# First feed-forward: expert results written to a row per token and choice, and the down weights loaded ahead of the bias rows

## The edit

In layer 0, the DRAM area has a row for each token and choice (1,250 rows, not 625). The sorted table holds N more for the second choice, so `row` names one of 1,250 rows, and `token` is taken from it by subtracting N where it is the second. The scatters write, without adding, and don't wait for one another; a buffer of `y` is used again when its own write has landed. The copy of x to DRAM is gone. At the end both rows of each token are loaded into memory that held the up weights, GpSimd adds the two, and VectorE adds the sum to x. In both layers the bias rows are placed by DMAs that GpSimd issues before its gathers, so that SyncE goes from its stores straight to the loads of the last three experts.

```diff
@@ -1130,6 +1130,7 @@
         token = sb("token", [128, FTILES], I32)
         row = sb("row", [128, FTILES], I32)
         empty = sb("empty", [128, FTILES], FP32)
+        second = sb("second", [128, FTILES], FP32)
         gate = sb("gate", [128, FTILES], FP32)
         mg2 = sb("mg2", [128, EXP], FP32) if layer == 0 else None
         b1 = sb("b1", [FH, EXP, 2], FP32) if layer == 0 else K.small["b1"]
@@ -1146,12 +1147,14 @@
             "router_loaded", "small_loaded", "pool_ready", "rt_ready", "rt_hi", "rt_lo", "logits_ready", "diff_ready", "exp_ready", "norm_ready",
             "root_ready", "members_ready", "ranked", "hots_ready", "tabled", "experts_ready", "tokens_ready", "rows_ready", "gates_ready",
             "b2_ready", "b2_placed", "stored", "seeded", "down_loaded", "cut_hi", "cut_lo", "set_merged", "set_cut", "set_stored", "turned", "evicted", "up_ready", "relu_ready", "h_ready", "h_hi", "h_lo",
-            "down_ready", "y_ready", "scattered")}
+            "down_ready", "y_ready", "scattered", "choices_added", "x_added")}
         s_down = [K.sem("f%d_down_chunk%d" % (layer, c)) for c in range(DOWNS)]
         gathered = [K.sem("f%d_gathered%d" % (layer, u)) for u in range(XS)]
         s_set = [K.sem("f%d_set%d" % (layer, u)) for u in range(2)]
         summed = [K.sem("f%d_summed%d" % (layer, i)) for i in range(NT)]
-        acc = K.y_dram if layer == 0 else K.out
+        s_wrote = [K.sem("f%d_wrote%d" % (layer, u)) for u in range(YS)]
+        if layer == 0:
+            sums = K.up[:, :, :, :, :].rearrange("q a k e f -> q (a k e f)")[0:P, 0:4 * NT * C].bitcast(FP32).rearrange("p (i a c) -> p i a c", i=NT, a=2)
         pX = psum[:, 0:2, :].bitcast(FP16).rearrange("p b n -> p (b n)")[:, 0:2 * C]
         pU = [psum[0:FH, 2 + b, 0:256].rearrange("p (t n) -> p t n", t=2) for b in range(2)]
         pY = [psum[:, 4 + 2 * b:6 + 2 * b, 0:HC] for b in range(2)]
@@ -1187,10 +1190,8 @@
                         eng.dma_start(w_down[0:FH, a, :, t, :], K.down_dram[:, a, :].rearrange("e (t p c) -> t p e c", t=2, c=C)[t]).then_inc(s["down_loaded"], 16)
             eng.wait_ge(T.s["lo_ready"], NT)
             eng.dma_start(K.xn_dram.rearrange("(i p) c -> p i c", p=P), parts[:, :, :, :].rearrange("p i a c -> p i (a c)")).then_inc(s["stored"], 16)
-            eng.dma_start(acc.rearrange("(i p) c -> p i c", p=P), K.x[:, :, :]).then_inc(s["seeded"], 16)
-            eng.wait_ge(s["b2_ready"], 1)
-            for e in range(EXP):
-                eng.dma_start(w_down[FH:FH + 1, :, e, 1, :], b2p[e:e + 1, :, :]).then_inc(s["b2_placed"], 16)
+            if layer == 1:
+                eng.dma_start(K.out.rearrange("(i p) c -> p i c", p=P), K.x[:, :, :]).then_inc(s["seeded"], 16)
             if layer == 0:
                 for e in range(DOWNS, EXP):
                     eng.wait_ge(s["cut_lo"], e - DOWNS + 1)
@@ -1205,13 +1206,17 @@
                     if e + 2 < EXP:
                         load_set(e + 2)
                 eng.wait_ge(s["set_stored"], 16 * EXP)
-            eng.wait_ge(s["b2_placed"], 16 * EXP)
             eng.wait_ge(s["stored"], 16)
-            eng.wait_ge(s["scattered"], 16 * FTILES)
             if layer == 0:
+                for u in range(YS):
+                    eng.wait_ge(s_wrote[u], 16 * len(range(u, FTILES, YS)))
+                eng.wait_ge(s["up_ready"], FTILES)
+                both = K.y_dram.rearrange("(a n) c -> n a c", a=2)
                 for i in range(NT):
                     for p, q in ((0, 112), (112, P)):
-                        eng.dma_start(K.x[p:q, i, :], acc[i * P + p:i * P + q, :]).then_inc(summed[i], 16)
+                        eng.dma_start(sums[p:q, i, :, :], both[i * P + p:i * P + q, :, :]).then_inc(summed[i], 16)
+            else:
+                eng.wait_ge(s["scattered"], 16 * FTILES)
 
         @block.gpsimd
         def _(eng):
@@ -1223,7 +1228,7 @@
             eng.iota(iota8[:, :], pattern=[[1, EXP]], base=0, channel_multiplier=0, **loose).then_inc(s["pool_ready"], 1)
             eng.iota(steps[:, :], pattern=[[128, FTILES + 1]], base=0, channel_multiplier=0, **loose).then_inc(s["pool_ready"], 1)
             eng.iota(lane[:, :], pattern=[[1, 128]], base=-128, channel_multiplier=0, **loose).then_inc(s["pool_ready"], 1)
-            eng.iota(values[:, :, 0].rearrange("p (a i) -> p a i", a=2), pattern=[[0, 2], [P, NT]], base=1, channel_multiplier=1, **loose).then_inc(s["pool_ready"], 1)
+            eng.iota(values[:, :, 0].rearrange("p (a i) -> p a i", a=2), pattern=[[0 if layer else N, 2], [P, NT]], base=1, channel_multiplier=1, **loose).then_inc(s["pool_ready"], 1)
             eng.memset(hT[:, :, 0, :, :], 1.0).then_inc(s["pool_ready"], 1)
             eng.memset(hT[:, :, 1, :, :], 0.0).then_inc(s["pool_ready"], 1)
             eng.memset(every[:, :], 1.0).then_inc(s["pool_ready"], 1)
@@ -1242,13 +1247,21 @@
 
             def scatter(t):
                 eng.wait_ge(s["y_ready"], t + 1)
+                if layer == 0:
+                    eng.indirect_dma_start(out=K.y_dram, out_offset=bass.IndirectOffsetOnAxis(ap=row[:, t:t + 1], axis=0),
+                                           in_=y[:, t % YS, :], in_offset=None, bounds_check=2 * N - 1, oob_is_err=False
+                                           ).then_inc(s_wrote[t % YS], 16)
+                    return
                 if t == 0:
                     eng.wait_ge(s["seeded"], 16)
                 else:
                     eng.wait_ge(s["scattered"], 16 * t)
-                eng.indirect_dma_start(out=acc, out_offset=bass.IndirectOffsetOnAxis(ap=row[:, t:t + 1], axis=0),
+                eng.indirect_dma_start(out=K.out, out_offset=bass.IndirectOffsetOnAxis(ap=row[:, t:t + 1], axis=0),
                                        in_=y[:, t % YS, :], in_offset=None, bounds_check=N - 1, oob_is_err=False, compute_op=ALU.add
                                        ).then_inc(s["scattered"], 16)
+            eng.wait_ge(s["b2_ready"], 1)
+            for e in range(EXP):
+                eng.dma_start(w_down[FH:FH + 1, :, e, 1, :], b2p[e:e + 1, :, :]).then_inc(s["b2_placed"], 16)
             eng.wait_ge(s["stored"], 16)
             eng.wait_ge(s["tokens_ready"], 1)
             for t in range(XS):
@@ -1258,7 +1271,13 @@
                 if t + XS < FTILES:
                     gather(t + XS)
                 scatter(t)
-            eng.wait_ge(s["scattered"], 16 * FTILES)
+            eng.wait_ge(s["b2_placed"], 16 * EXP)
+            if layer == 0:
+                for i in range(NT):
+                    eng.wait_ge(summed[i], 32)
+                    eng.tensor_tensor(sums[:, i, 0, :], sums[:, i, 0, :], sums[:, i, 1, :], ALU.add).then_inc(s["choices_added"], 1)
+            else:
+                eng.wait_ge(s["scattered"], 16 * FTILES)
 
         pool_ready = 9 + layer
 
@@ -1371,8 +1390,13 @@
             eng.tensor_scalar(exp_row[:, :], number_row[:, :], EXP - 1.0, None, ALU.min).then_inc(s["experts_ready"], 1)
             eng.wait_ge(s["tabled"], 1)
             table = psum[:, 6, 0:3 * FTILES].rearrange("p (v t) -> p v t", v=3)
-            eng.tensor_scalar(token[:, :], table[:, 0, :], -1.0, 0.0, ALU.add, ALU.max).then_inc(s["tokens_ready"], 1)
-            link(eng.tensor_scalar(empty[:, :], table[:, 0, :], 0.0, 2.0 * N, ALU.is_equal, ALU.mult))
+            if layer == 0:
+                link(eng.tensor_scalar(second[:, :], table[:, 0, :], N + 1.0, -float(N), ALU.is_ge, ALU.mult))
+                link(eng.scalar_tensor_tensor(second[:, :], table[:, 0, :], -1.0, second[:, :], ALU.add, ALU.add))
+                eng.tensor_scalar(token[:, :], second[:, :], 0.0, None, ALU.max).then_inc(s["tokens_ready"], 1)
+            else:
+                eng.tensor_scalar(token[:, :], table[:, 0, :], -1.0, 0.0, ALU.add, ALU.max).then_inc(s["tokens_ready"], 1)
+            link(eng.tensor_scalar(empty[:, :], table[:, 0, :], 0.0, 4.0 * N, ALU.is_equal, ALU.mult))
             eng.scalar_tensor_tensor(row[:, :], table[:, 0, :], -1.0, empty[:, :], ALU.add, ALU.add).then_inc(s["rows_ready"], 1)
             link(eng.tensor_copy(gate[:, :], table[:, 1, :]))
             link(eng.tensor_tensor(gate[:, :], gate[:, :], table[:, 2, :], ALU.add))
@@ -1401,7 +1425,9 @@
                     merge(t // 2, t % 2)
             if layer == 0:
                 for i in range(NT):
-                    eng.wait_ge(summed[i], 32)
+                    eng.wait_ge(s["choices_added"], i + 1)
+                    eng.tensor_tensor(K.x[:, i, :], K.x[:, i, :], sums[:, i, 0, :], ALU.add).then_inc(s["x_added"], 1)
+                    eng.wait_ge(s["x_added"], i + 1)
                     measure(K, eng, i)
 
         @block.scalar
@@ -1436,7 +1462,9 @@
 
             def weigh(t):
                 eng.wait_ge(s["down_ready"], t + 1)
-                if t >= YS:
+                if t >= YS and layer == 0:
+                    eng.wait_ge(s_wrote[t % YS], 16 * (t // YS))
+                elif t >= YS:
```

(2 more changed lines are left out.)

## The computation

```python
flat = layernorm(x)                                  # 625 x 768
probs = softmax(flat @ router_w.T)                   # 8 experts
top_w, top_i = top_k(probs, 2)
top_w = top_w / top_w.sum(-1)
out = 0
for e in range(8):
    w_e = sum(top_w * (top_i == e))
    h = gelu(flat @ w1[e] + b1[e])                   # 192 hidden
    out = out + w_e * (h @ w2[e] + b2[e])
x = x + out
```

## Where the time went without the edit

| | |
|---|---|
| profiled execution | 1566.67 us, span 1564.3 us |
| mean granted TensorE clock | 0.862 of full speed |
| busy share of the span: PE, DVE, ACT, POOL | 80%, 56%, 46%, 40% |
| the phase around the change | begins near 489 us, ends near 704 us |
| VectorE on 125x768: subtraction of the high part | 954 ns each |
| sum loaded back into x: ten transfers, 1,875 KB in all | issued from 693.0 to 696.7 us |
| VectorE statistics of x, 125x384, ten | 552 ns each, after a wait of 18.0 us in all for the rows loaded back |

### One profiled run, no edit

How to read it: one execution, slowest core, us unless ns; L and a number is a source line. 1 busy time by engine, 2 the same in 40 slices (tenths; PEclk the granted TensorE clock), 3 DMA queues, 4 the chain that set the end, 5 groups by cost and what they waited for, 6 DMA issues and landing times. The chain is left out here.

```text
span 1564.3 us, 32056 instructions
## 1 busy us (share of the span) xinstructions
PE 1247.9 (80%) x9846; PEld 938.1 (60%) x9847; DVE 880.7 (56%) x1703; ACT 725.3 (46%) x1089; POOL 632.7 (40%) x604
## 2 busy tenths in 40 slices
PE   8999584883866377846889999999999976863996
PEld 6777464783644365635666666666666644543775
DVE  8962667896566533325466666566666536664000
ACT  8994411874133253425354554456555434221554
POOL 0077746773500113322255555555555540011233
PEclk9998585895867579876999999999999996975899
DMA  3000200002034577747599999989999886735442
GB/s 129 1 1 4 82 17 1 1 1 73 18 91 119 180 248 206 209 97 295 180 247 273 271 287 273 275 237 299 285 276 285 243 232 181 210 84 177 86 98 52
DMA packets 116063, 247.39 MB, mean 158 GB/s; under 512 B 23588, under 2 KB 53537, under 8 KB 115990
## 3 DMA queue, kind: packets, MB, share of 16 engines
q1 hardware_dynamic: 80310, 162.88, 31.0%
q0 software_dynamic: 35680, 83.54, 23.8%
HBM read 215.14 MB, written 60.28 MB: 176 GB/s over the span
## 5 line engine op out<-in xcount | busy, mean ns | idle before, releaser
L627 PE MATMUL r_pO<-ring,r_rowsT 128*128 x2520 | 421.6, 326 | 0.0
L627 PEld LDWEIGHTS r_pO<-ring,r_rowsT 128*128 128x128 f16 x2520 | 243.9, 98 | 154.3 <-issue 0.7
L1837 DVE SCALAR_TENSOR_TENSOR ring<-q_wstage,ring 128x768 f16<-128x768 f32 x198 | 175.2, 953 | 58.8 <-ACT ring L1796 56.7
L1777 POOL DMA_INDIRECT acc_dram<-r_msg,r_scol x70 | 126.2, 1803 | 160.9 <-ACT r_msg L1825 77.0
L1796 ACT ACTIVATE ring<-q_wstage 128x768 f16<-128x768 f32 x198 | 148.8, 830 | 26.1 <-issue 26.1
L1825 ACT ACTIVATE r_msg<-r_pO,slot_inv 128x768 f32<-128x768 f32 x70 | 62.8, 896 | 190.8 <-PE r_pO L627 190.7
L477 POOL DMA_INDIRECT slot_inv<-qinv_dram,slot_pair x112 | 125.7, 1122 | 57.2 <-issue 33.5
L432 POOL DMA_INDIRECT slot_dram<-table_record,table_rowi x80 | 101.3, 1267 | 102.7 <-issue 102.1
L395 PE MATMUL acc<-oh_d,oh_s 125*125 125x512 f16 (+1 forms) x800 | 134.9, 308 | 0.0
L1898 PE MATMUL r_pT<-r_S,q_parts 128*128 128x128 f16 x852 | 101.0, 222 | 8.9 <-DVE r_S L1854 6.3
L1844 DVE TENSOR_TENSOR r_rowsT<-r_pT,r_rowsT 128x512 f16<-128x512 f32 x71 | 48.8, 688 | 98.9 <-ACT r_rowsT L1805 98.8
(11 more groups left out here) (398 smaller groups left out, 2416.3 us busy)
## 6 DMA issues: line engine op xcount, KB each, us to landing
q_wstage<-in_L_gnn_W_rel_dram SPq DMA_DIRECT2D x33, 2304.0 KB, 14.9
stage<-in_L_gnn_W_dram SPq DMA_DIRECT2D x6, 768.0 KB, 7.2
wparts<-in_L_ffn_w_dram SPq DMA_DIRECT2D x8, 576.0 KB
f_stage<-in_L_ffn_w_dram SPq DMA_DIRECT2D x8, 576.0 KB, 11.7
f_stage<-in_L_ffn_w_fast_dram SPq DMA_DIRECT2D x8, 576.0 KB, 6.1
f_stage<-in_L_ffn_w_slow_dram SPq DMA_DIRECT2D x8, 576.0 KB, 7.9
f_stage<-in_L_ffn_h_fast_dram SPq DMA_DIRECT2D x8, 576.0 KB, 9.1
down_dram<-f_stage SPq DMA_DIRECT2D x8, 576.0 KB
```

Source lines behind the costliest of these rows:

```text
L627: ins = eng.matmul(out, x, w[:, h * n:(h + 1) * n], start=first and x is xh and w is wh, stop=last and x is xl, **kw)
L1777: eng.indirect_dma_start(out=K.acc_dram[u % 2], out_offset=bass.IndirectOffsetOnAxis(ap=scol[:, u:u + 1], axis=0), in_=msg[:, u, :], in_of ...
L1837: ins_ = eng.scalar_tensor_tensor(wring[:, slot, 1, k, :], wstage[:, slot, k, :], W_SCALE, wring[:, slot, 0, k, :], ALU.mult, ALU.subtract)
```

## Expected

It took bias-row transfers ahead of the down loads to bound the start and ordered scatters the loop, with DMA next at 6.1 us per tile; -13 -25 +7 = -31 us gave 1533 us, 8 in 10 between 1522 and 1546.

## On the chip

The edit saved 1.6% of the run time.

The changed kernel takes 1537.48 us (median of 4 executions, 1534.08 to 1541.18) against 1563.99 us before: ratio 0.9838, interval 0.9815 to 0.9862. The profiled execution, the slowest of the four, has a span of 1538.6 us against 1564.3.

What follows compares the result with a forecast made beforehand.

Steps and rivals of the forecast that it cites:

- the start: Before the first up-projection: down loads no longer behind bias-row transfers, seed copy gone; gather, turn and eviction then set it; -13 us.
- the loop: First feed-forward's tile loop: scatters freed from waiting for one another, 7.66 to 6.1 us per tile; -25 us.
- the tail: End of the first feed-forward: 3.8 MB read back instead of 1.9, plus additions on GpSimd and VectorE; +7 us.
- the extrapolation from 230 GB/s at a share of 0.77: Loop: 1.76 MB per tile would need 5.9 us with DMA engines at a share of 1; 6.1 us taken.
- ruled out at 5.3 us per tile: Loop: PE alone is not the next limit, from 113 matmuls of 60 per tile in 10 us.
- The term for the bytes: Tail: reading back 3.8 MB at near 300 GB/s costs some 6 us.
- the 2 estimated: Tail: the additions on GpSimd and VectorE cost 2 us beside the bytes.
- the rounding down for overlap: Tail: 6 us for bytes and 2 for additions taken as 7 us in all.
- the slower end: GpSimd builds bias-row transfers slowly, gathers 15 us late, loop DMA-bound at 7.6 us, tail costs 15: about 1575 us; slower 0.04.

## Review

### Why the prediction was right about the time, and where it was wrong

The kernel went from 1563.99 to 1537.48 us, where 1533 was predicted with 1522 to 1546 as the range. The sum was -13 for the start, -25 for the loop and +7 for the tail; the traces give -15.4, -25.1 and +13.0. So the tail's term was about half of what was measured. How close the loop's term came can't be told within some 6 us, as three executions of the same loop took 110.6, 111.1 and 105.1 us.

**The main cause.** The phase became 27.5 us shorter: the loop over 17 token tiles gave 25.1 us and the start 15.4, and the tail took back 13.0. The main cause is that the scatters no longer add in order. Before, GpSimd's scatters added into shared DRAM rows, and each had to wait for the landing of the one before: 14 did, 68.5 us in all. It takes the two together: the loop was 135.7 us with both and 110.6 with neither, 115.8 with the order put back alone (1543.38 us for the kernel) and 114.3 with the adding put back alone (1542.95 us). An adding scatter holds the DMA engines longer and lands later (median 5.8 against 5.2 us, neither in order), and most of that becomes time only where a successor waits for the landing; it delays the next gather too, since GpSimd issues in order, and TensorE's waits for gathered rows were 23.9 us before and 10.6 after. Other transfers seem to have their part: in the second layer of the kernel before, where the same scatters add in order into shared rows with no weight loads beside them, they came 6.04 us apart, against 7.66 here. Order and adding together on rows of their own were not run. The Trainium skill, page "DMA: Bandwidth & Descriptors", section "Rules for kernel authors", says that an accumulating DMA reads its destination and writes it later with nothing holding the bytes between, and that one has to wait for the earlier DMA's semaphore. No run here tried to break that rule: a row for each token and choice makes the wait unnecessary, and the adding with it.

**The loop's size was right, its reason only in part.** The prediction named the order of the scatters as the limit, and said that DMA engines busy all the time would set the next one, 5.9 us per tile, and took 6.1. The spacing is 6.09 us. DMA traffic does hold the loop there: with two of three weight loads left out for six of the eight experts beside the loop, it fell to 5.41 us. But the engines are busy 0.71 of the loop, not all of it. The step that failed is the extrapolation from 230 GB/s at a share of 0.77, read in one stretch of 20 us, to a full share, which gave 5.9 us per tile: over the whole loop the engines' busy time was 0.68 x 137.5 / 17 = 5.5 us per tile before, and it is 0.71 x 112.4 / 17 = 4.7 after, since the adding itself took some 13 us of all 16 engines. What the traffic costs is gathers that come late well before the mean share is 1, 10.6 us of waiting. The rest is TensorE, which the prediction ruled out at 5.3 us per tile from a stretch at full clock: its 999 matmuls of the loop took 103.5 us at 0.87 of the clock before and take 97.3 at 0.93 after, 5.7 us per tile and 87% of the loop. That two limits, one taken too high and one too low, meet at 6.1 is in part luck.

**The start's size was nearly right, its cause mostly wrong.** The prediction said that eight bias-row transfers holding SyncE's queue for 21.6 us kept the last three down loads back, and gave their move the weight, with the copy of x (1.9 MB to DRAM, issued just ahead) as an addition. The runs show the reverse. With the bias rows moved alone, in the kernel before, the three loads themselves took 17.9 us to be issued behind the copy, and the start fell from 65.05 to 59.9 us. With everything changed but the bias rows left on SyncE ahead of the loads, it was 49.5 us, as with the full change (49.7), and the kernel took 1536.76 us. So the removal of the copy brings the 15.4 us, and the move of the bias rows 5.1 with the copy there and none without. The 21.6 us were for the most part time that the bias rows waited in SyncE's queue, not their own cost: the first took 10.2 us and the second 4.5, beside 0.9 for the shortest, and without the copy all eight took 10.4. This was to be seen in the trace of the kernel before, and in its second layer as well, where the first bias row behind a copy of the same size took 14.6 us and the median one 0.55. The Trainium skill, page "DMA: Bandwidth & Descriptors", section "Issuing engines are not separate DMA queues", says that starting transfers on several engines saves only the time on the sequencer that starts them, usually a small one. The runs agree where the queue was free, and with the copy ahead that time was not small: 17.9 us for three issues.

**The tail was under-sized.** It was priced at +7 us and measured +13.0. The term for the bytes was 6 us, from a rate near 300 GB/s; the read-back ran at 209 GB/s after and at 206 before, so the doubled bytes cost 9.1 us (18.4 instead of 9.3). With half of the bytes left out the tail was 20.3 us instead of 27.2. The additions' share behind the last landing is 2.9 us (3.9 instead of 1.0), against the 2 estimated, and the rounding down for overlap had no ground. Another 1.5 us lie in the step to the next phase (2.6 instead of 1.1); what it waits for wasn't isolated. These terms less 0.5 us between the last scatter and the first load are the 13.0.

**What was said of the slower end**, that GpSimd would build the bias-row transfers slowly and the gathers come 15 us late, didn't come: GpSimd issued the eight bias rows in 4.2 us, while idle, and the first gather began 39.9 us after the phase's first transfer instead of 39.5.

### What to carry to other kernels

A long issue in a queue of transfers may be the wait for a large transfer ahead of it, not its own cost: look at the lengths one by one, and at what stands in front, before moving it. Beside the weight loads, scatters that add and have to be ordered cost far more than either property alone; in the second layer, without such loads, they came as close together as the plain ones here. If a row for each contribution can be had, write without order and pay for reading more back, at the rate that the same loads show in the trace and not at the best rate of the kernel. A mean DMA share below 1 doesn't say that traffic costs nothing; whether it does is read from the waits for gathered rows.

### What the runs showed of the hardware that was not expected

- SyncE's issues stall behind a large transfer in its queue: each of three loads of 576 KB took 0.31 us to issue with the copy of 1.9 MB away, and 10.66, 5.47 and 1.71 us with it ahead. The DMA engines weren't full meanwhile: while the bias rows stood behind the copy in the kernel before (510.6 to 532.3 us), their mean share was 0.32. What holds the queue wasn't isolated.
- An adding scatter of 128 rows of 768 float32 occupies GpSimd for 1.58 us and a plain one for 1.00 (medians of 17). For the loop's gathers and scatters, at about the same bytes, it takes 3403 packets instead of 2466 and about 13 us more of all 16 engines.
- Side by side, additions on GpSimd and VectorE slow each other down. With half of the read-back, VectorE's 125x768 addition took 2.21 us once and then 1.17, against 0.96 where GpSimd stood still, and GpSimd's (a row added to itself) 2.18 in the median, against 1.47 for the first, which began while VectorE stood still. The statistics between them, with one input, kept their 1.02 us. The Trainium skill, page "SBUF — State Buffer", section "Who interferes with whom", says that a VectorE instruction with two SBUF inputs contends with a GpSimd instruction that reads SBUF, and one with at most one, outside the two-port modes, does not; the trace agrees with both.
- One execution of the same loop differs from the next by up to 6 us (110.6, 111.1, 105.1 us), which is about as much as the changed kernel's times spread (1534.08 to 1541.18).
